# Last retention tile: feed-forward quarters placed around the output product and its norm, one low part on VectorE, inner values in other banks, last norm by quarters

## The edit

In the step of tile 15 (`more == 0`), TensorE does the feed-forward output of tile 14 in parts: quarter 0 ahead of the output product of tile 15, quarters 1 and 2 behind it, quarter 3 behind the turning of the norm. VectorE does the low parts of `f` earlier, measures and normalises tile 13 ahead of adding the retention of tile 15, and makes the low part of `b` itself, which GpSimd did. In the last step the hidden values go to two banks of `banks`, each quarter of the output goes to a bank of its own, and the last norm is measured and applied a quarter at a time, with the old x plus the norm's offset made ahead by GpSimd in the place of `xn2`. New semaphores are left out of this diff, and so are some lines of context.

```diff
...
@@ -1316,6 +1318,15 @@
             return isinstance(a.n, int) and a.n == n
+        final = whole(NL * NT - 1)
+        last_old = xn2
+        def hidden_ps(b, f):
+            return banks[:, f % 2, :] if b.n == final.n else w_ps[:, f % 2, :]
+        def fed_ps(b, s):
+            return (w_ps[:, s, 0:D] if s < 2 else rm_ps[:, s - 2, 0:D]) if b.n == final.n else feed_ps[:, s, :]
@@ -1343,9 +1354,11 @@
                 sp.wait_ge(ffn2_done, NT)
                 load(FFN2)
-                with sp.Fori(1, NT) as t:
+                for t in range(1, NT - 1):
                     sp.wait_ge(final_done, t)
                     sp.dma_start(x_old[:, :, :], view[t]).then_inc(x_old_in, 16)
+                sp.wait_ge(bT_done, final.n + 1)
+                sp.dma_start(last_old[:, :, :], view[NT - 1]).then_inc(last_old_in, 16)
@@ -1383,8 +1396,8 @@
                 def feed(b, f):
                     act.wait_ge(ffn1_done, KF * b.n + f + 1)
-                    nc.scalar.activation(act_f[:, f, :], w_ps[:, f % 2, :], ACT.Gelu, bias=ffn1_b[:, b.layer, f:f + 1]).then_inc(act_done, 1)
-                    nc.scalar.activation(f_hi[:, f, :], w_ps[:, f % 2, :], ACT.Gelu, bias=ffn1_b[:, b.layer, f:f + 1]).then_inc(f_hi_done, 1)
+                    nc.scalar.activation(act_f[:, f, :], hidden_ps(b, f), ACT.Gelu, bias=ffn1_b[:, b.layer, f:f + 1]).then_inc(act_done, 1)
+                    nc.scalar.activation(f_hi[:, f, :], hidden_ps(b, f), ACT.Gelu, bias=ffn1_b[:, b.layer, f:f + 1]).then_inc(f_hi_done, 1)
@@ -1392,7 +1405,10 @@
                             feed(b, f)
                         root("f", after(b, -1))
-                        root("f", b)
+                        _, mv, std = norms["f"][:3]
+                        for s in range(SUB):
+                            act.wait_ge(last_var, s + 1)
+                            nc.scalar.activation(std[:, s:s + 1], mv[:, s, 1:2], ACT.Sqrt, bias=eps[:, :]).then_inc(last_std, 1)
                         return
@@ -1405,8 +1421,8 @@
                     high_gated(a)
                     if more == 0:
+                        root("f", after(b, -1))
                         root("2", a)
-                        root("f", after(b, -1))
                         high_b(a)
@@ -1491,6 +1507,10 @@
                     b, more = around(a)
                     if a is None:
+                        pool.wait_ge(last_old_in, 16)
+                        carry(3)
+                        pool.tensor_tensor(last_old[:, :, :], last_old[:, :, :], normf[:, 1:2, :].broadcast_to([P, SUB, D]),
+                                           ALU.add).then_inc(last_old_done, 1)
                         finish(after(b, -1))
@@ -1508,7 +1528,8 @@
                         for piece in FFN1:
                             split_piece(piece)
-                    low_b(a)
+                    if more:
+                        low_b(a)
                     add_bias(a, 1, xn2_done, fed)
@@ -1634,6 +1655,10 @@
                                       ALU.subtract).then_inc(f_lo_done, 1)
+                def low_b(t):
+                    dve.wait_ge(b_hi_done, t.n + 1)
+                    dve.tensor_tensor(b_lo[:, :, :], full[:, :, :], b_hi[:, :, :].bitcast(F32), ALU.subtract).then_inc(b_lo_done, 1)
                 def add_retention(a):
@@ -1651,6 +1676,35 @@
                     dve.wait_ge(added, b.n + 1)
                     measure("f", b)
+                stepped = [0]
+                def link(ins):
+                    stepped[0] += 1
+                    ins.then_inc(last_step, 1)
+                    dve.wait_ge(last_step, stepped[0])
+                def measure_last(s):
+                    stats, mv = norms["f"][:2]
+                    dve.wait_ge(last_fed, s + 1)
+                    dve.wait_ge(fed, final.n + 1)
+                    link(dve.tensor_tensor(tile_of(final, s), tile_of(final, s), fed_ps(final, s), ALU.add))
+                    dve.memset(carrier[:, 3:4], 0.0)
+                    link(dve.bn_stats(stats[:, s, :], tile_of(final, s)))
+                    dve.memset(carrier[:, 3:4], 0.0)
+                    dve.bn_aggr(mv[:, s, :], stats[:, s, :]).then_inc(last_var, 1)
+                def finish_last(s):
+                    _, mv, std, rstd = norms["f"][:4]
+                    dve.wait_ge(last_std, s + 1)
+                    dve.wait_ge(last_old_done, 1)
+                    dve.reciprocal(rstd[:, s:s + 1], std[:, s:s + 1]).then_inc(last_step, 1)
+                    stepped[0] += 1
+                    link(dve.scalar_tensor_tensor(tile_of(final, s), tile_of(final, s), mv[:, s, 0:1], normf[:, 0, :],
+                                                  ALU.subtract, ALU.mult))
+                    dve.scalar_tensor_tensor(tile_of(final, s), tile_of(final, s), rstd[:, s:s + 1], last_old[:, s, :],
+                                             ALU.mult, ALU.add).then_inc(final_done, 1)
@@ -1660,8 +1714,14 @@
                                 measure_final(after(b, -1))
                         normalise_f(after(b, -1))
-                        add_feed(b)
-                        measure_final(b)
+                        for s in range(SUB):
+                            measure_last(s)
+                            if s == 1:
+                                finish_last(0)
+                            if s == 2:
+                                finish_last(1)
+                                finish_last(2)
+                        finish_last(SUB - 1)
                         return
@@ -1671,20 +1731,26 @@
                         if k < UPDATES:
                             update_state(a.batch, k)
+                        if more == 0 and b is not None and c == SUB - 1:
+                            for f in FEEDS[c - 1] + FEEDS[c][:1]:
+                                low_feed(b, f)
+                            gate_result(a, c)
+                            continue
                         gate_result(a, c)
                                 low_feed(b, f)
                     if b is not None:
-                        for f in FEEDS[SUB - 1]:
+                        for f in FEEDS[SUB - 1][int(more == 0):]:
                             low_feed(b, f)
                     if more == 0:
+                        measure_final(after(b, -1))
+                        normalise_f(after(b, -1))
                         add_retention(a)
                         measure_retained(a)
-                        measure_final(after(b, -1))
                         normalise_2(a)
                         scale_b(a)
-                        normalise_f(after(b, -1))
+                        low_b(a)
                         add_feed(b)
@@ -1725,15 +1791,6 @@
                 normalise_1(whole(1))
                 steps(dve, step)
-                last = whole(NL * NT - 1)
-                normalise_f(last)
-                for r, op in ((0, ALU.mult), (1, ALU.add)):
-                    dve.wait_ge(xf_done, NT + r)
-                    dve.tensor_tensor(tile_of(last), tile_of(last),
-                                      normf[:, r:r + 1, :].broadcast_to([P, SUB, D]), op).then_inc(xf_done, 1)
-                dve.wait_ge(xf_done, NT + 2)
-                dve.wait_ge(x_old_in, 16 * NT)
-                dve.tensor_tensor(tile_of(last), tile_of(last), x_old[:, :, :], ALU.add).then_inc(added, 1)
@@ -1840,9 +1897,7 @@
                     if f >= 2:
                         pe.wait_ge(f_hi_done, KF * b.n + f - 1)
-                    elif a is None:
-                        pe.wait_ge(added, b.n)
-                    else:
+                    elif a is not None:
                         pe.wait_ge(v_done, 2 * a.n + f + 1)
@@ -1850,22 +1905,25 @@
                     for k in range(KD):
                         w = slice(f * P, (f + 1) * P)
-                        last = split3(pe, w_ps[:, f % 2, :], w1_hi[:, k, w], w1_lo[:, k, w], b_hi[:, k, :], b_lo[:, k, :],
+                        last = split3(pe, hidden_ps(b, f), w1_hi[:, k, w], w1_lo[:, k, w], b_hi[:, k, :], b_lo[:, k, :],
                                       k == 0, k == KD - 1)
                     last.then_inc(ffn1_done, 1)
-                def feed_out(b):
+                def feed_out(b, subs=range(SUB)):
                     pe.wait_ge(f_hi_done, KF * (b.n + 1))
                     if is_number(b, NT * b.layer):
                         weights_ready(pe, b.layer, FFN2)
-                    for s in range(SUB):
+                    for s in subs:
                         t = slice(s * P, (s + 1) * P)
                             if s == 0:
                                 pe.wait_ge(f_lo_done, KF * b.n + f + 1)
-                            last = split3(pe, feed_ps[:, s, :], f_hi[:, f, t], f_lo[:, f, t], w2_hi[:, f, :], w2_lo[:, f, :],
+                            last = split3(pe, fed_ps(b, s), f_hi[:, f, t], f_lo[:, f, t], w2_hi[:, f, :], w2_lo[:, f, :],
                                           f == 0, f == KF - 1)
```

(12 more changed lines are left out.)

## The computation

```python
for i in range(N_LAYERS):
    ln_x = layer_norm(x, ln1_g[i], ln1_b[i])
    p = ln_x @ proj_w[i] + proj_b[i]
    q, k, v, xo = jnp.split(p, 4, axis=-1)
    ...
    scores = jnp.einsum('bhld,bhmd->bhlm', q, k) * D[None]
    ret = jnp.einsum('bhlm,bhmd->bhld', scores, v)
    ret = ret.transpose(0, 2, 1, 3).reshape(Bx, Lx, D_MODEL)
    ret = ret * jax.nn.silu(xo)
    ret = ret @ reto_w[i] + reto_b[i]
    x = x + ret
    h = layer_norm(x, ln2_g[i], ln2_b[i])
    h = jax.nn.gelu(h @ ffn1_w[i] + ffn1_b[i], approximate=False) @ ffn2_w[i] + ffn2_b[i]
    x = x + h
return layer_norm(x, lnf_g, lnf_b)
```

## The kernel as it stood

| what | value |
|---|---|
| median of 3 runs | 1531.19 us (1527.48 to 1531.32) |
| the profiled execution's own time | 1527.78 us |
| its span | 1525.9 us |
| TensorE busy | 1339.6 us, 88% of the span |
| VectorE, ScalarE, GpSimd busy | 1028.3, 596.3, 648.9 us |

### One profiled run, no edit

The page is one execution under the profiler, slowest core; times in us unless marked ns, Lnnn a source line. Parts: engine busy times, 40 slices in busy tenths (PEclk is TensorE's granted clock), DMA queues, the critical chain, the costliest instruction groups (busy, mean ns, idle before and its releaser), DMA issues. The chain is left out here.

```text
span 1525.9 us, 30606 instructions
## 1 busy us (share of the span) xinstructions
PE 1339.6 (88%) x11824; PEld 1098.0 (72%) x11824; DVE 1028.3 (67%) x2359; ACT 596.3 (39%) x1006; POOL 648.9 (43%) x508
## 2 busy tenths in 40 slices
PE   3899998478999999999998999999998637999993
PEld 2479995267888887887887887887787524699962
DVE  5854664768777777867767777877775377556634
ACT  6335664213343334234344233334333345266630
POOL 4765505524232232424334342543461455755045
PEclk9899999779999999999999999999999868999997
DMA  9987757500000000000010000000000051577544
GB/s 335 360 273 253 242 169 228 177 15 1 2 1 2 1 2 2 1 2 32 12 56 2 1 15 2 16 15 2 15 15 1 14 194 45 186 247 235 189 151 138
DMA packets 109323, 139.18 MB, mean 91 GB/s; under 512 B 11776, under 2 KB 95616, under 8 KB 109184
## 3 DMA queue, kind: packets, MB, share of 16 engines
q1 hardware_dynamic: 94784, 101.56, 20.4%
q0 software_dynamic: 12288, 33.57, 6.6%
q10 hardware_dynamic: 2112, 2.10, 0.4%
HBM read 71.66 MB, written 65.54 MB: 90 GB/s over the span
## 5 line engine op out<-in xcount | busy, mean ns | idle before, releaser
L1603 DVE TENSOR_TENSOR l_probs<-l_banks,l_past 128x512 f32<-128x512 f32 x256 | 159.9, 681 | 33.9 <-PE l_banks L1793 33.6
L1462 POOL TENSOR_TENSOR l_g_lo<-l_q,l_g_hi 128x1024 fp32r<-128x1024 f32 x16 | 53.8, 3361 | 266.3 <-ACT l_g_hi L1377 266.3
L79 PE MATMUL l_w_ps<-l_w_hi,l_f_hi 128*128 128x256 f32 x512 | 152.5, 298 | 15.7 <-DVE l_f_lo L1634 13.9
L1386 ACT ACTIVATE l_act_f<-l_w_ps,l_ffn_b 128x512 f32<-128x512 f32 x128 | 88.2, 689 | 190.6 <-PE l_w_ps L81 184.5
L80 PE MATMUL l_w_ps<-l_w_lo,l_f_hi 128*128 128x256 f32 x512 | 145.8, 285 | 0.0
L81 PE MATMUL l_w_ps<-l_w_hi,l_f_lo 128*128 128x256 f32 x512 | 145.7, 285 | 0.0
L79 PE MATMUL l_w_ps<-l_b_hi,l_w_hi 128*128 128x512 f32 x256 | 110.3, 431 | 13.4 <-POOL l_b_lo L1458 13.4
L79 PEld LDWEIGHTS l_w_ps<-l_w_hi,l_f_hi 128*128 128x128 f32 x512 | 99.0, 193 | 25.2 <-DVE l_f_lo L1634 23.0
L1634 DVE TENSOR_TENSOR l_f_lo<-l_act_f,l_f_hi 128x512 fp32r<-128x512 f32 x128 | 98.6, 818 | 18.1 <-ACT l_f_hi L1387 18.1
L597 POOL DMA_INDIRECT a_picked<-rows,a_pos_i x64 | 64.3, 1005 | 90.8 <-issue 69.5
L81 PE MATMUL l_w_ps<-l_b_hi,l_w_lo 128*128 128x512 f32 x256 | 102.0, 398 | 0.0
(11 more groups left out here) (376 smaller groups left out, 4022.1 us busy)
## 6 DMA issues: line engine op xcount, KB each, us to landing
rows<-a_zeros SPq DMA_DIRECT2D x15, 1024.0 KB, 12.6
a_xb<-rows SPq DMA_DIRECT2D x46, 256.0 KB
rows<-a_yb SPq DMA_DIRECT2D x46, 256.0 KB, 3.1
b_xb<-rows SPq DMA_DIRECT2D x46, 256.0 KB, 3.3
rows<-b_yb SPq DMA_DIRECT2D x46, 256.0 KB, 2.6
a_w_in<-in_moe_w SPq DMA_DIRECT2D x15, 384.0 KB, 12.7
b_w_in<-in_moe_w SPq DMA_DIRECT2D x15, 384.0 KB, 8.4
l_w<-in_ffn_w SPq DMA_DIRECT2D x8, 512.0 KB, 6.9
```

Source lines behind the costliest of these rows:

```text
L79: tensor.matmul(out, w_hi, x_hi, start=start, stop=False)
L1386: nc.scalar.activation(act_f[:, f, :], w_ps[:, f % 2, :], ACT.Gelu, bias=ffn1_b[:, b.layer, f:f + 1]).then_inc(act_done, 1)
L1603: dve.tensor_tensor(probs[c % 2][:, r * w:(r + 1) * w].rearrange("p (h n) -> p h n", n=P), banks[:, r, :].rearrange("p (h n) -> p h n", n= ...
```

## Forecast, written ahead of the run

A chain of waits at the end of the retention, with no engine full, was taken to set the time. Terms of 16.7 + 1.5 + 6 = 24 us, less 1 us, gave 1531.2 - 23 = 1508 us, range 1502 to 1515.

## Measured

Run time went down by 1.6%.

The kernel after takes 1506.01 us (median of 4 runs, 1504.08 to 1506.64) where the kernel before took 1531.22 us (median of 4 runs beside them). The ratio is 0.9838, with a 95% interval of 0.9823 to 0.9854: 22.4 to 27.1 us less. The profiled execution of after took 1506.52 us, its span is 1504.4 us.

A forecast was written before the change was run, and what follows sets the result against it.

The forecast's parts named there:

- 1 us for contention: Whole sum: 1 us taken off the 24 us for contention and links between small VectorE operations.
- the main one: Low part of b, moved from GpSimd to VectorE: first inner product 16.7 us earlier, with 7.4 us of earlier terms included.
- The output product of tile 15 earlier: TensorE, tile 15: quarter 0 of tile 14's feed-forward fills the idle time; product at full clock ends about 1.5 us earlier.
- Scaling of the turned norm 7.4 us earlier: VectorE, tile 15: two quarters ahead instead of the whole output; scaling near 1176.7, 7.4 us with the output product's term.
- The first inner product of tile 15's feed-forward 16.7 us earlier in all: TensorE: with the low part on VectorE, about 1.3 us, it starts near 1180.7 in place of 1197.37.
- The slow start of the inner products gone: TensorE, inner products: little idling, so the slow clock of 0.50 until 1201 goes; another 1.5 us.
- The tail 6 us shorter: VectorE behind TensorE's last product: 8.8 us falls to the last quarter's share, near 2.8 us, gaining 6 us.
- did not hold the barrier: GpSimd's last three passes, 7.9 us, end near 1206, under the new end near 1209, but not by much.
- The way to a slower kernel that the prediction named: Second expert block: TensorE's clock 0.8 instead of about 0.95 loses some 40 us, ending near 1548; slower had chance 0.02.

## Review

### Why the prediction was right

The forecast was 1508 us, between 1502 and 1515 us, from a sum of 24 us less 1 us for contention; measured were 1506.01 us. The mechanism was right: the chain of waits up to the barrier shortened, and what stands behind it moved forward. Two of its terms were too large, and the main one was put on one of two cures. The stretch of the trace from VectorE's last gating product of tile 15 to the start of the second expert block became 22.2 us shorter (71.9 us before, 49.8 us after).

The main cause of the outcome is that the low part of tile 15's normed input no longer stands on GpSimd behind the three passes that finish tile 13. TensorE had waited 13.35 us for it; it now waits 1.17 us. With the low part put back on GpSimd and the norm of tile 13 put back behind scaling, the wait was 10.45 us again and the stretch 10.6 us longer, nearly half of the 22.2 us. The rest is TensorE's order (7.0 us) and the last norm by quarters (4.7 us), each measured with that part alone put back. The prediction put the main part on the move of the low part to VectorE. The runs show that the change cures the wait twice. With the low part alone put back on GpSimd the stretch grew by only 1.2 us, since tile 13 is normalised early and GpSimd stood idle for 5.0 us ahead of the low part. With the low part alone moved to VectorE in the kernel before, the stretch was 7.0 us shorter.

Step by step, as the prediction had it:

- The output product of tile 15 earlier, by filling TensorE's idle time with a quarter of tile 14's output: 1.5 us were forecast from the faster clock, 2.0 us measured (VectorE adds its result 7.22 us behind that last gating product, 9.22 us before). 1.5 us of it are TensorE's order: with that order alone put back, the addition stood at 8.72 us. TensorE's wait fell from 4.64 to 1.15 us, and the granted clock, which had been 0.66 from 1167 to 1172 us (a mean of its two levels, 0.50 at 1.2 GHz and 1.00 at 2.4 GHz), was 1.00. The Trainium skill has this in "TensorE: Matmul & The Clock Gate", section "What's actually happening": the engine's clock is gated by its recent activity. The trace agrees as far as it goes: 4.64 us of idle time were followed by a lower clock, 1.15 us were not. The other 0.5 us has no term in the prediction: GpSimd's low part of the gated values, which TensorE waits for ahead of the output product, took 2.37 us in place of 2.83 us. Where VectorE makes most low parts of `f` ahead of the last gating product it took 2.34 to 2.37 us, in all six kernels; where VectorE makes them behind it, 2.83 us, in both. No run puts that order back alone.
- Scaling of the turned norm 7.4 us earlier: 6.2 us measured. This is the first term that was mis-sized. The steps behind the sum were taken with the durations of before, where normalising took 1.38 us; it took 3.34 us after, and TensorE then waited 1.44 us for it, the most that this can have cost. The early norm of tile 13 had put GpSimd's pass from 1174.34 to 1176.73 us beside it. With that order undone the same normalising took 1.38 us; with TensorE's order put back, where the pass ended 0.65 us behind the start of the normalising, 1.78 us.
- TensorE's order itself carries 7.0 us: with the product first and all four quarters ahead of the turned norm, as before, and the rest as changed, the stretch was 56.7 us in place of 49.8 us.
- The first inner product of tile 15's feed-forward 16.7 us earlier in all: 15.6 us measured (34.92 to 19.35 us behind the last gating product). It carries the 1.2 us by which scaling missed. The low part itself took 1.23 us, forecast 1.3.
- The slow start of the inner products gone: 1.5 us forecast, 2.0 us measured. From the first inner product to the first output matmul it took 15.48 us before and 13.51 us after, with the granted clock at 1.00 in place of 0.50 in the first 4 us.
- The tail 6 us shorter: 4.65 us measured, 8.85 to 4.20 us. This is the second term that was mis-sized, 4.2 us where 2.8 us were forecast. GpSimd's passes of tile 14 ended at 1207.9 us, ahead of VectorE's end, so they did not hold the barrier, as forecast; but they held VectorE inside the tail. Two fused operations took 1.70 and 1.54 us beside a pass and 0.47 us without one, and the last quarter was added 1.7 us after TensorE had ended. With those passes left out, the tail was 2.70 us, near the 2.8 us of the forecast. With the whole last norm put back as it was, the tail was 8.87 us.

The terms as measured close the sum: 15.57 us for the first inner product, with both early steps in it, 1.97 us for its slow start and 4.65 us for the tail make 22.2 us. So do the runs that each undid one part: 10.6 + 7.0 + 4.7 = 22.3 us. The two mis-sized terms, 1.2 and 1.4 us too large, are of one kind, and the 1 us taken off for contention covered less than half of them; 0.5 us by which the start of the inner products gained beyond its term went the other way. So it is in part luck that the 23 us forecast and the 22.2 us of the stretch lie so close: the 1 us for contention came from no row. The measured medians differ by 25.2 us, 3 us more than the stretch. The two profiled executions differ by 21.3 us (1527.78 and 1506.52 us), and repeated executions of before alone lie between 1525.5 and 1534.3 us; the 22.2 us lie just below the interval of 22.4 to 27.1 us, and with the 0.5 us by which the second expert block was shorter in the profiled pair just inside it. The profiled execution of before lay 3.4 us under its median and that of after 0.5 us above, which is how 21.3 us become 25.2 us. Why executions of one kernel differ by that much stays open.

The way to a slower kernel that the prediction named, a lower clock in the second expert block, did not come: that block took 291.5 us at a clock of 0.91 before and 291.0 us at 0.92 after. Its price did not follow from its figures either. If all of the 290 us goes by the clock, 0.8 in place of 0.95 costs 54 us and not some 40 us; 40 us is what 0.8 in place of the 0.91 of the trace would cost.

### What to carry to other kernels

Where an engine waits for a short piece of work, look at what stands ahead of that piece in its engine's queue; moving the piece and moving what stands ahead of it can each be the whole cure, and then the second brings little (1.2 us here). Before work is moved beside another engine's, take its duration from a stretch where that engine was busy too: both terms that came out too large rested on durations read beside an idle GpSimd. When a wait is taken away, look for the next one in line: with the low part alone moved to VectorE, TensorE then waited for VectorE to free the PSUM banks of the hidden values, and 2.2 of the 9.3 us expected were lost to it.

### What the runs showed of the hardware

In the last norm, a VectorE operation that reads two SBUF tiles did not run slowly along a GpSimd pass that was already running; it ended just behind the pass. The fused operation (subtract the mean, multiply by the norm's gain) listed from 1203.45 us ended at 1205.15 us, and the pass beside it at 1204.88 us; the same operation of the next quarter ended at 1208.21 us, the pass at 1207.92 us. Each took 0.47 us once the passes were left out. It seems to have gone the other way too: a fused operation that started at 1205.19 us, between two passes, took its plain 0.48 us, and the pass that followed took 2.61 us in place of 2.40 us. Operations of VectorE with one input in PSUM took 0.41 and 0.42 us beside the passes, as without them. The Trainium skill states this in "SBUF — State Buffer", section "Who interferes with whom": a VectorE instruction with two SBUF inputs contends with a GpSimd instruction that reads SBUF, and "Whoever issues first gets the shared pair for the whole instruction" (said there of VectorE's 2-port modes). By that rule, the traces agree.

The normalising, which reads one tile and two columns of scalars, did the same. Four of them took 3.34 us where a pass ended 2.22 us behind their start, 1.78 us where it ended 0.65 us behind it, and 1.38 us beside an idle GpSimd.
